# Field-pair products on eight cores: the weight split moved from GpSimd to ScalarE and VectorE, three pairs ahead

## What was changed

ScalarE makes the high part of each weight piece from pair 3 on, VectorE the low part, and GpSimd has no instructions of the kernel left. The pieces are split three pairs ahead in place of four, so pair 3 is split in the loop and no longer in the head. ScalarE makes the high part at the top of its loop, ahead of its wait for the product of the pair; VectorE makes the low part where it made the high part. All low parts count on one semaphore, and ScalarE's wait for the bias moves into the first turn of its loop. The line `if m == VECTOR_PIECES - 2`, which places `x_lo` of field 1 in VectorE's head, is not edited.

```diff
@@
 
 
 SPLIT_LEAD = 4
-VECTOR_PIECES = sum(first < SPLIT_LEAD for first, _, _ in W_PIECES)
+W_SPLIT_LEAD = 3
+VECTOR_PIECES = sum(first < W_SPLIT_LEAD for first, _, _ in W_PIECES)
 
 
 
@@ -81,7 +82,7 @@
 def w_splits(n):
 
     return [m for m, (first, _, _) in enumerate(W_PIECES)
-            if (0 < first < SPLIT_LEAD if n is None else first - SPLIT_LEAD == n)]
+            if (0 < first < W_SPLIT_LEAD if n is None else first - W_SPLIT_LEAD == n)]
 
 
 def x_splits(n):
@@ -126,7 +127,7 @@
         x_loaded = [sem(f"x_loaded{field}") for field in range(1, FIELDS)]
         bias_loaded = sem("bias_loaded")
         w_hi_made = sem("w_hi_made")
-        vector_w_split = sem("vector_w_split")
+        act_w_hi_made = sem("act_w_hi_made")
         w_split = sem("w_split")
         first_x_hi_made = sem("first_x_hi_made")
         first_x_split = sem("first_x_split")
@@ -146,10 +147,15 @@
 
         def wait_w_split(engine, n):
 
-            if W_PIECES_DONE[n] <= VECTOR_PIECES:
-                engine.wait_ge(vector_w_split, W_PIECES_DONE[n])
+            engine.wait_ge(w_split, W_PIECES_DONE[n])
+
+        def wait_w_loaded(engine, m):
+
+            if m < HEAD_PIECES:
+                engine.wait_ge(head_w_loaded[m], 16)
             else:
-                engine.wait_ge(w_split, W_PIECES_DONE[n] - VECTOR_PIECES)
+                duo = m - HEAD_PIECES
+                engine.wait_ge(duo_loaded[duo % DUO_SEMS], 16 * (duo // DUO_SEMS + 1))
 
         @block.sync
         def _(sp):
@@ -205,21 +211,20 @@
         @block.vector
         def _(dve):
             def make_w_hi(m):
-                if m < HEAD_PIECES:
-                    dve.wait_ge(head_w_loaded[m], 16)
-                else:
-                    duo = m - HEAD_PIECES
-                    dve.wait_ge(duo_loaded[duo % DUO_SEMS], 16 * (duo // DUO_SEMS + 1))
+                wait_w_loaded(dve, m)
                 raw, k = w_at(W_PIECES[m], RAW_SLOTS)
                 split, _ = w_at(W_PIECES[m], WEIGHT_SLOTS)
                 nc.vector.tensor_copy(w_hi[:, split, k], w_raw[:, raw, k]).then_inc(w_hi_made, 1)
 
             def make_w_lo(m):
-                dve.wait_ge(w_hi_made, m + 1)
+                if m < VECTOR_PIECES:
+                    dve.wait_ge(w_hi_made, m + 1)
+                else:
+                    dve.wait_ge(act_w_hi_made, m - VECTOR_PIECES + 1)
                 raw, k = w_at(W_PIECES[m], RAW_SLOTS)
                 split, _ = w_at(W_PIECES[m], WEIGHT_SLOTS)
                 nc.vector.tensor_tensor(w_lo[:, split, k], w_raw[:, raw, k], w_hi[:, split, k].bitcast(F32),
-                                        ALU.subtract).then_inc(vector_w_split, 1)
+                                        ALU.subtract).then_inc(w_split, 1)
 
             def make_first_x_lo(k):
                 dve.wait_ge(first_x_hi_made, k + 1)
@@ -266,7 +271,7 @@
                     if row >= HEAD_ROWS:
                         make_x_hi(row)
                 for m in w_splits(n):
-                    make_w_hi(m)
+                    make_w_lo(m)
                 for row in x_splits(n):
                     make_x_lo(row)
 
@@ -284,19 +289,6 @@
                 nc.vector.tensor_scalar(result[:, CHUNK_SLOTS[c], half, rows], chunk_product[:, c],
                                         bias_sb[:, n, half:half + 1], None, ALU.add).then_inc(chunk_biased, 1)
 
-        @block.gpsimd
-        def _(pool):
-            def make_w_lo(m):
-                pool.wait_ge(w_hi_made, m + 1)
-                raw, k = w_at(W_PIECES[m], RAW_SLOTS)
-                split, _ = w_at(W_PIECES[m], WEIGHT_SLOTS)
-                nc.gpsimd.tensor_tensor(w_lo[:, split, k], w_raw[:, raw, k], w_hi[:, split, k].bitcast(F32),
-                                        ALU.subtract).then_inc(w_split, 1)
-
-            for n in range(N):
-                for m in w_splits(n):
-                    make_w_lo(m)
-
         @block.tensor
         def _(pe):
             def products(u, half, k, terms, start, stop):
@@ -320,7 +312,7 @@
                 pe.wait_ge(w_hi_made, k + 1)
                 for half in range(HALVES):
                     products(0, half, k, [(w_hi, x_hi)], first, False)
-                pe.wait_ge(vector_w_split, k + 1)
+                pe.wait_ge(w_split, k + 1)
                 for half in range(HALVES):
                     products(0, half, k, [(w_lo, x_hi)], False, False)
                 pe.wait_ge(first_x_split, k + 1)
@@ -350,6 +342,12 @@
                     made = nc.scalar.activation(x_hi[:, row % SPLIT_SLOTS, k], x_raw[:, row, k], ACT_IDENTITY)
                 made.then_inc(head_x_hi_made, 1)
 
+            def make_w_hi(m):
+                wait_w_loaded(act, m)
+                raw, k = w_at(W_PIECES[m], RAW_SLOTS)
+                split, _ = w_at(W_PIECES[m], WEIGHT_SLOTS)
+                nc.scalar.activation(w_hi[:, split, k], w_raw[:, raw, k], ACT_IDENTITY).then_inc(act_w_hi_made, 1)
+
 
             for k in range(HALVES):
                 act.dma_start(w_raw[:, 0, k], w_first[k]).then_inc(head_w_loaded[k], 16)
@@ -364,11 +362,15 @@
             for row in x_splits(None):
                 make_x_hi(row)
 
-            act.wait_ge(bias_loaded, 16)
             for u, (n, halves, rows) in enumerate(UNITS):
+                if halves.start == 0:
+                    for m in w_splits(n):
+                        make_w_hi(m)
                 for row in x_splits(n):
                     if row < HEAD_ROWS:
                         make_x_hi(row)
+                if u == 0:
+                    act.wait_ge(bias_loaded, 16)
                 act.wait_ge(multiplied, u + 1)
                 if u >= RESULT_SLOTS:
                     act.wait_ge(stored[u % RESULT_SLOTS], 16 * (u // RESULT_SLOTS))
```

## The program it belongs to

```python
# emb: (4096, 16, 256) f32; weight: (120, 256, 256) f32; bias: (120, 256) f32
row_idx, col_idx = np.triu_indices(16, k=1)            # 120 pairs of fields
p, q = emb[:, row_idx], emb[:, col_idx]
out = jnp.einsum('bpe,pef->bpf', p, weight) * q + bias  # (4096, 120, 256) f32
```

## The kernel as it stood

| | before |
|---|---|
| time, median of 3 runs | 341.73 us (341.59 to 343.35) |
| profiled execution: time, span of the slowest core | 341.77 us, 340.2 us |
| TensorE matmuls (PE), busy | 332.0 us (98%) |
| VectorE (DVE) | 215.2 us (63%) |
| ScalarE (ACT) | 165.7 us (49%) |
| GpSimd (POOL) | 145.2 us (43%) |
| DMA | 103.20 MB, mean 303 GB/s |
| chain that ended last | PE 93%, DMA 3%, DVE 1%, issue 1% |

### One profiled run, no edit

How to read it: one execution, slowest core, us unless ns; L and a number is a source line. 1 busy time by engine, 2 the same in 40 slices (tenths; PEclk the granted TensorE clock), 3 DMA queues, 4 the chain that set the end, 5 groups by cost and what they waited for, 6 DMA issues and landing times.

```text
span 340.2 us, 4767 instructions; the slowest of 8 cores (338.4 to 340.2 us)
## 1 busy us (share of the span) xinstructions
PE 332.0 (98%) x1465; PEld 272.5 (80%) x1465; DVE 215.2 (63%) x222; ACT 165.7 (49%) x249; POOL 145.2 (43%) x64
## 2 busy tenths in 40 slices
PE   7899999999999999999999999999999999999994
PEld 4678888888888888888888888888888888888884
DVE  2699767667555655555565655557575676777794
ACT  3166644454545444544545444455444455545444
POOL 0045464552535435353544535354435525353520
PEclk9999999999999999999999999999999999999999
DMA  6999999999999999999999999999999999989546
GB/s 169 302 334 317 302 329 303 343 294 350 306 339 305 337 319 306 337 314 338 316 324 323 331 334 308 329 301 331 299 295 298 313 325 263 306 268 292 201 183 248
DMA packets 29689, 103.20 MB, mean 303 GB/s; under 512 B 3296, under 2 KB 3936, under 8 KB 29664
## 3 DMA queue, kind: packets, MB, share of 16 engines
q1 hardware_dynamic: 29232, 102.50, 95.8%
q10 hardware_dynamic: 432, 0.39, 0.4%
HBM read 39.97 MB, written 62.91 MB: 302 GB/s over the span
## 4 chain that ended last, share of the span: by engine, by line
PE 93%; DMA 3%; DVE 1%; issue 1%; SPq 0%; ACT 0%; DVEq 0%; ACTq 0%
PE xw L307 93%; DMA x_raw<-x 3%; ACT x_hi L350 0%; DVE chunk_product L278 0%; SPq L157 0%; SPq L183 0%; DVE w_lo L221 0%; DVE product L260 0%; DVE w_hi L215 0%; DVE result L284 0%; DVE x_lo L239 0%; DVEq L283 0%; DVEq L280 0%; DVEq L282 0%; DVEq L259 0%
## 5 line engine op out<-in xcount | busy, mean ns | idle before, releaser
L376 ACT ACTIVATE result<-product,bias_sb 128x512 f32<-128x512 f32 x239 | 159.9, 717 | 160.3 <-DMA out<-result 85.8
L293 POOL TENSOR_TENSOR w_lo<-w_raw,w_hi 128x1024 fp32r<-128x1024 f32 (+1 forms) x60 | 145.0, 2416 | 181.8 <-DVE w_hi L215 181.8
L260 DVE TENSOR_TENSOR product<-xw,x_raw 128x1024 f32<-128x1024 f32 (+1 forms) x121 | 146.4, 1210 | 110.4 <-PE xw L307 72.1
L307 PE MATMUL xw<-x_hi,w_lo 128*128 128x512 f32 (+1 forms) x482 | 187.3, 389 | 1.3 <-DVE w_lo L221 1.2
L307 PE MATMUL xw<-x_hi,w_hi 128*128 128x512 f32 (+1 forms) x482 | 186.9, 389 | 1.4 <-DVE w_hi L215 0.8
L307 PE MATMUL xw<-x_lo,w_hi 128*128 128x512 f32 (+1 forms) x482 | 186.9, 388 | 0.0
L307 PEld LDWEIGHTS xw<-x_hi,w_lo 128*128 128x128 f32 x482 | 90.4, 188 | 21.6 <-issue 3.2
L307 PEld LDWEIGHTS xw<-x_hi,w_hi 128*128 128x128 f32 x482 | 90.3, 188 | 20.5 <-issue 2.1
L307 PEld LDWEIGHTS xw<-x_lo,w_hi 128*128 128x128 f32 x482 | 90.4, 188 | 18.9 <-issue 0.3
L215 DVE CAST w_hi<-w_raw 128x1024 fp32r<-128x1024 f32 (+2 forms) x65 | 42.6, 656 | 6.8 <-DMA w_raw<-w_first 6.1
L239 DVE TENSOR_TENSOR x_lo<-x_raw,x_hi 128x1024 fp32r<-128x1024 f32 x14 | 18.6, 1328 | 3.7 <-ACT x_hi L350 3.2
(11 more groups left out here) (4 smaller groups left out, 0.5 us busy)
## 6 DMA issues: line engine op xcount, KB each, us to landing
out<-result SPq DMA_DIRECT2D x118, 512.0 KB, 14.0
w_raw<-weight SPq DMA_DIRECT2D x56, 512.0 KB, 14.4
x_raw<-x SPq DMA_DIRECT2D x15, 512.0 KB, 14.6
w_raw<-w_head SPq DMA_DIRECT2D x7, 256.0 KB, 10.2
out<-result SPq DMA_DIRECT2D x3, 256.0 KB, 3.7
x_raw<-x_first SPq DMA_DIRECT2D x2, 256.0 KB, 4.3
w_raw<-w_first ACTq DMA_DIRECT2D x2, 128.0 KB, 4.8
out<-result SPq DMA_DIRECT2D x1, 128.0 KB, 3.0
```

The lines of the kernel that those rows point to most:

```text
L260: nc.vector.tensor_tensor(product[:, u % PRODUCT_SLOTS, halves, rows], xw[:, u % PSUM_SLOTS, halves, rows], x_raw[:, j, halves, rows], ALU ...
L293: nc.gpsimd.tensor_tensor(w_lo[:, split, k], w_raw[:, raw, k], w_hi[:, split, k].bitcast(F32), ALU.subtract).then_inc(w_split, 1)
L307: done = nc.tensor.matmul(xw[:, u % PSUM_SLOTS, half, rows], w[:, n % WEIGHT_SLOTS, k, f], xs[:, row, k, rows], start=start and t == 0, st ...
L376: added = nc.scalar.activation(result[:, u % RESULT_SLOTS, half, rows], product[:, u % PRODUCT_SLOTS, half, rows], ACT_IDENTITY, bias=bias ...
```

## A guess before measuring

The prediction took TensorE to bound the kernel, busy 332.0 of 340.2 us. It added 2.7 us lost at the start and 1 us for the steady part to 341.7 us, giving 345.4 us, range 342.8 to 349.0.

## On the chip

The edit cost 1.4% of the run time.

| | before | after |
|---|---|---|
| time, median | 342.01 us (341.59 to 343.35) | 347.15 us (345.55 to 347.53) |
| ratio after / before | | 1.0139, 95% interval 1.0111 to 1.0167 |
| profiled execution: time, span of the slowest core | 341.77 us, 340.2 us | 345.55 us, 344.0 us |
| mean of the spans of the eight cores | 339.3 us | 341.7 us |
| TensorE matmuls (PE) | 332.0 us | 332.7 us |

The kernel is 1.4% slower.

What follows compares the result with a forecast made beforehand.

Steps and rivals of the forecast that it cites:

- TensorE bounds the kernel, and freeing GpSimd is worth nothing: Whole kernel: TensorE is busy 332.0 of 340.2 us, so time taken from GpSimd is worth nothing by itself.
- Pair 2 starts near 16.6 us and 2.7 us are lost: Start: x_lo of field 1 moves ahead of pair 2's split; pair 2 starts near 16.6, not 12.99; some 2.7 us lost.
- The steady part may cost 1 us, as the margin shrinks to 0.6 us: Steady part: w_lo ends near 155.7, pair n+3 starts near 156.3; later stores make TensorE wait, 1 us allowed.
- The idle stretch might lower the clock: Start: the new idle stretch of 3.6 us might lower TensorE's granted clock for a while; not in the 345.4 us.
- the sum: Whole kernel: 341.7 us, plus 2.7 at the start and 1 in the steady part, gives 345.4 us.
- the direction: Whole kernel: slower by over 0.5%, given a chance of 0.80.
- the main term: Start: some 2.7 us lost as pair 2 and then pair 3 start later behind x_lo of field 1.

## Afterwards

### Why the prediction was right

The main cause, stated outright: the change counts fewer weight pieces in VectorE's head, and the line that places x_lo of field 1 counts from that number, so x_lo moved ahead of pair 2's weight split. TensorE then waits for pair 2 until field 1 has landed and been split, 3.58 us on the slowest core where it waited 0.78 us before, for pair 3, and the wait is followed by a lower clock, 1.57 us more. With the lead of four pairs given back, and the weights still split by ScalarE and VectorE, the kernel took 341.66 us, 0.28% under the kernel before with an interval that holds no difference; with x_lo moved to the early place in that same kernel it took 346.3 and 347.1 us.

- **"TensorE bounds the kernel, and freeing GpSimd is worth nothing."** Right. From 30 to 320 us TensorE did 1281 matmuls before and 1282 after on the slowest core, and VectorE's 26 and ScalarE's 55 us of added work had room. With the lead of four given back and GpSimd still idle the time was 341.66 us, no faster and no slower than the kernel before.
- **"Pair 2 starts near 16.6 us and 2.7 us are lost."** Right: on the slowest core pair 2 started at 16.54 us, and the added wait was 3.58 less 0.78, or 2.80 us. That it fits to the tenth is luck, as field 1 happened to land on this core as late as on the one of the trace before; on the eight cores of that execution pair 2 started from 14.30 to 16.54 us, and in a second trace of the changed kernel as late as 17.45. The step that made this possible was to follow what stands next in VectorE's order and which load it waits for.
- **"The steady part may cost 1 us, as the margin shrinks to 0.6 us."** Wrong in size: the cost was zero in two traces of the changed kernel, and the margin near 3.0 us in the middle of the slowest core's run. The estimate kept ScalarE's delay behind late stores, 85.8 us of waits before; on the slowest core after there were none, and ScalarE made the high part as soon as the result ahead of it was done. Why the stores held nothing up in that execution was not tried. The path itself is real: with x_lo moved behind the whole head, one core had 43.5 us of waits for stores, and its TensorE waited twice for a late low part, 0.6 us in all.
- **"The idle stretch might lower the clock."** It was named as a risk and left out of the sum; it belonged in it. In the profiled execution nine matmul steps took 3.64 in place of 2.07 us. With the wait filled by 24 matmuls that do no part of the computation, no undisturbed core's mean clock was under 0.996 and the kernel took 344.65 and 345.08 us, 0.5% over the kernel before in place of 1.4%. So about 2 us of the slowest core's loss are the clock, while the sum fell short by 1.75 us (345.4 forecast, 347.15 measured). By luck the 1 us allowed for the steady part, which did not occur, made up for some of what the clock took; the direction and the main term were not luck.
- **The metric.** The sum was made on the slowest core of one trace. The mean core lost 2.4 us in the profiled executions; the time lost 4.8 (1.39% of 342) because it takes the slowest core, in the profiled execution the one on which field 1 came latest and the clock fell. That spread over cores was not a term of its own in the forecast. It may also be why a repeat of the change gave 0.95% (0.59 to 1.30): the mean of its cores was the same, 342.2 and 342.1 us.

The lead of three has a smaller cost of its own. With x_lo moved behind the whole head the kernel took 344.11 us, 0.39% over the kernel before (interval −0.01 to 0.78), which is not clear of noise; the mean of its cores, 341.2 us, lies 1.5 over the kernel before. Pair 3, now split in the loop, stands behind x_lo and the first product there, and TensorE waited up to 2.30 us for it.

### What to carry to other kernels

When a constant changes, look for every line that counts from it: here an index kept its text and moved a late-waiting instruction ahead of work that TensorE needed sooner. On an engine whose instructions run in order, place what waits for a late load behind everything whose inputs are already there. Price a wait of the matmul engine near the start as the wait and the slower matmuls that can follow it (here 3.58 and 1.57 us), and on the core where the load lands last.

### What the runs showed of the hardware

- The clock did not follow the length of a wait alone: with x_lo behind the whole head it fell after waits of 2.16 and 2.30 us for pair 3, and with the change after waits of 2.76 and 3.58 us for pair 2, but it stayed full after one of 2.46 us on another core. When it fell, matmuls of 512 columns began 0.425 us apart in place of 0.23, and from 20.96 us on, after nine slow steps without a gap, they were 0.23 us apart again.
- Without GpSimd at work VectorE's cast of 128x1024 f32 to x_hi took 682 ns in the mean where it took 922, and the subtraction for x_lo 1222 in place of 1328. The Trainium skill ("SBUF — State Buffer", section "SBUF: two separate sides") says that VectorE, in some of its forms, and GpSimd lock a shared pair of ports against each other; these durations agree with that, and no run here separates it from other causes. It was worth nothing to the time, since VectorE was not the bound.
- ScalarE copied 128x1024 in one instruction in 1.05 us, where two of 128x512 took 1.15.
